# Cross attention with a head's split rows in one half of TensorE's array, and score tiles paired on opposite halves

## The edit

Each head gets its own half of the array's 128 rows: 48 rows of split pieces (`KS`) and 2 rows for the maximum (`KT`), at row 0 for even heads and row 64 for odd ones. The slab of keys shrinks from 16 heads to 8, and a pack is loaded by 12 transfers in place of 9. Score tiles run over heads first, with the parity swapped, so that a score tile and the transposed score tile behind it stand in opposite halves. The maximum is negated and split by VectorE while it is still per token (`split_maximum`), so one turn and one copy by ScalarE bring both parts. The value bias goes into the gated output bias before the loop (a product with the output weights), and the projected values are copied by ScalarE, not added to by VectorE. The banks are 3, 2 and 2 for scores, transposed scores and tasks; tasks at place A stand behind the value products. `PV_AT`, the place of the value products, and the order of the tasks are unchanged.

```diff
@@ -28,8 +28,11 @@
 PACKS = 4
 HP = HEADS // PACKS
 SLABS = HEADS // 2
-S_BANKS, T_BANKS, M_BANKS = 2, 2, 3
-A_AT, PV_AT = 1, 1
+S_BANKS, T_BANKS, M_BANKS = 3, 2, 2
+A_AT, PV_AT = 2, 1
+KP = P // 2
+KS = 3 * DK
+KT = KS + 2
 LN_EPS = 1e-5
 RMS_EPS = 1e-6
...
-        bv_sb = sb("bv", [P, D])
+        bv_sb = sb("bv", [P, DH])
+        bv_wide = sb("bv_wide", [P, DH, P])
...
-        k_slab = sb("k_slab", [P, HEADS, T], F32R)
+        k_slab = sb("k_slab", [P, SLABS, T], F32R)
...
-        m_hi = sb("m_hi", [HP, T], F32R)
-        m_lo = sb("m_lo", [HP, T], F32R)
+        m_tok = sb("m_tok", [P, QT, 2 * HP], F32R)
+        m_rows = sb("m_rows", [2 * HP, T], F32R)
...
+        def score_tile(i):
+
+            return i // HP, i % HP ^ 1
...
-                for r, ks in enumerate((k_hi, k_lo, k_hi)):
+
+                def spread(words, parts):
                     for a in range(2):
-                        lo = 32 * p + DK * a
-                        sp.dma_start(k_words[32 * r + DK * a:32 * r + DK * a + DK, HP * p + a:HP * p + HP:2, :],
-                                     ks[lo:lo + DK, :, :].bitcast(F32)).then_inc(pack_loaded[p], 16)
+                        for r, part in enumerate(parts):
+                            at, lo = KP * a + DK * r, 32 * p + DK * a
+                            sp.dma_start(words[at:at + DK, 2 * p:2 * p + 2, :], part[lo:lo + DK, :, :].bitcast(F32))\
+                              .then_inc(pack_loaded[p], 16)
+
+                spread(k_words, (k_hi, k_lo, k_hi))
                 if p == 0:
                     for split in (q_hi_ready, q_lo_ready):
                         sp.wait_ge(split, 2 * b + 2)
-                for r, qs in enumerate((q_hi, q_hi, q_lo)):
-                    sp.dma_start(q_words[32 * r:32 * r + 32, 2 * p:2 * p + 2, :], qs[32 * p:32 * p + 32, :, :].bitcast(F32))\
-                      .then_inc(pack_loaded[p], 16)
+                spread(q_words, (q_hi, q_hi, q_lo))
...
-                for r, m in ((96, m_hi), (98, m_lo)):
+                for a in range(2):
                     for i in range(2):
-                        sp.dma_start(q_words[r:r + 2, 2 * p + i, :], m[2 * i:2 * i + 2, :].bitcast(F32))\
+                        sp.dma_start(q_words[KP * a + KS:KP * a + KT, 2 * p + i, :], m_rows[2 * a + i::HP, :].bitcast(F32))\
                           .then_inc(m_loaded[p % 2], 16)
...
-                    act.mul(m_hi[:, :], bank(kind, i)[0:HP, :], -1.0).then_inc(m_hi_ready, 1)
+                    act.copy(m_rows[:, :], bank(kind, i)[0:2 * HP, :]).then_inc(m_ready, 1)
+                elif kind == "V":
+                    act.wait_ge(v_done, 2 * b + i + 1)
+                    if not first:
+                        act.wait_ge(v_ready, QT * b)
+                    act.copy(v_new[:, 2 * i:2 * i + 2, :].rearrange("p t d -> p (t d)"), bank(kind, i)).then_inc(v_new_ready, 1)
...
-                elif kind == "m":
-                    dve.wait_ge(m_hi_ready, b + 1)
-                    dve.scalar_tensor_tensor(out=m_lo[:, :], in0=bank(kind, i)[0:HP, :], scalar=-1.0,
-                                             in1=m_hi[:, :].bitcast(F32), op0=ALU.mult, op1=ALU.subtract)\
-                       .then_inc(m_lo_ready, 1)
-                elif kind == "V":
-                    dve.wait_ge(v_done, 2 * b + i + 1)
-                    if not first:
-                        dve.wait_ge(v_ready, QT * b)
-                    dve.tensor_tensor(v_new[:, 2 * i:2 * i + 2, :], bank(kind, i).rearrange("p (t d) -> p t d", d=D),
-                                      bv_sb[:, :].unsqueeze(1).broadcast_to([P, 2, D]), ALU.add).then_inc(v_new_ready, 1)
...
-            def row_maximum(n, par, c, t, first=False):
-                i = 4 * c + t
+            def row_maximum(n, par, i):
+                t, j = score_tile(i)
                 dve.wait_ge(s_ready, 16 * n + i + 1)
-                if i == 0 and not first:
-                    dve.wait_ge(m_turned, n - 1)
-                dve.tensor_reduce(row_max[:, par, t, c:c + 1], ps_s[:, i % S_BANKS, :], AX.X, ALU.max).then_inc(max_done, 1)
+                at = 2 * (j % 2) + j // 2
+                dve.tensor_reduce(row_max[:, par, t, at:at + 1], ps_s[:, i % S_BANKS, :], AX.X, ALU.max).then_inc(max_done, 1)
+
+            def split_maximum(n, par, first=False):
+
+                dve.wait_ge(max_done, 16 * n + 16)
+                if not first:
+                    dve.wait_ge(m_turned, n)
+                dve.tensor_scalar(m_tok[:, :, 0:HP], row_max[:, par, :, :], -1.0, None, ALU.mult).then_inc(m_split, 1)
+                dve.wait_ge(m_split, 2 * n + 1)
+                dve.scalar_tensor_tensor(out=m_tok[:, :, HP:2 * HP], in0=row_max[:, par, :, :], scalar=-1.0,
+                                         in1=m_tok[:, :, 0:HP].bitcast(F32), op0=ALU.mult, op1=ALU.subtract)\
+                   .then_inc(m_split, 1)
...
-                    for t in range(2, 2 + 2 * scores):
-                        row_maximum(4 * b + p + 2, p % 2, c, t)
+                    for h in range(2, 2 + 2 * scores):
+                        row_maximum(n, p % 2, HP * c + h)
+                    if scores and c == HP - 1:
+                        split_maximum(n, p % 2)
...
-            dve.tensor_copy(q_slab[:, :, :], key_init[:, 0:1, :].broadcast_to([P, SLABS, T])).then_inc(slabs_set, 1)
-            dve.tensor_copy(k_slab[:, 0::2, :], key_init[:, 0:1, :].broadcast_to([P, HEADS // 2, T])).then_inc(slabs_set, 1)
+            dve.tensor_copy(bv_wide[:, :, :], bv_sb[:, :].unsqueeze(2).broadcast_to([P, DH, P])).then_inc(gbo_step, 1)
...
+            dve.wait_ge(bv_done, 1)
+            dve.wait_ge(gbo_step, 2)
+            dve.scalar_tensor_tensor(out=gated_bo[:, :], in0=ps_o[:, 0:D], scalar=gate[:, 0:1], in1=gated_bo[:, :],
+                                     op0=ALU.mult, op1=ALU.add).then_inc(gbo_step, 1)
...
-                    pe.wait_ge(max_done, 16 * b + 16)
+                    pe.wait_ge(m_split, 2 * b + 2)
                     for t in range(QT):
-                        mm = pe.transpose(ps[0:HP, t * P:(t + 1) * P], row_max[:, (i + 1) % 2, t, :], ident[:, :])
+                        mm = pe.transpose(ps[0:2 * HP, t * P:(t + 1) * P], m_tok[:, t, :].bitcast(F32), ident[:, :])
...
-                pe.matmul(ps_s[:, i % S_BANKS, :], q_slab[0:96, 2 * p + c // 2, t * P:(t + 1) * P],
-                          k_slab[0:96, HP * p + c, :], start=True, stop=True).then_inc(s_ready, 1)
+                t, j = score_tile(i)
+                rows, slab = slice(KP * (j % 2), KP * (j % 2) + KS), 2 * p + j // 2
+                pe.matmul(ps_s[:, i % S_BANKS, :], q_slab[rows, slab, t * P:(t + 1) * P], k_slab[rows, slab, :],
+                          start=True, stop=True).then_inc(s_ready, 1)
...
-                pe.matmul(ps_t[:, i % T_BANKS, :], k_slab[0:100, HP * p + h, c * P:(c + 1) * P],
-                          q_slab[0:100, 2 * p + h // 2, :], start=True, stop=True).then_inc(st_ready, 1)
+                rows, slab = slice(KP * (h % 2), KP * (h % 2) + KT), 2 * p + h // 2
+                pe.matmul(ps_t[:, i % T_BANKS, :], k_slab[rows, slab, c * P:(c + 1) * P], q_slab[rows, slab, :],
+                          start=True, stop=True).then_inc(st_ready, 1)
...
-                        if scores:
-                            max_scores(n, sp_, c, h, sb_)
                         if h == A_AT:
                             for t in tasks(b, k, "A", first, last):
                                 task(*t, before(b, k, "A", *t[:2], first, last))
+                        if scores:
+                            max_scores(n, sp_, HP * c + h, sb_)
                         exp_scores(b, p, c, h, first)
...
+            pe.wait_ge(gbo_step, 1)
+            for h in range(DH):
+                mm = pe.matmul(ps_o[:, 0:D], bv_wide[:, h, :], wo_sb[:, h, :], start=(h == 0), stop=(h == DH - 1))
+            mm.then_inc(bv_done, 1)
```

More of the change, by code:

```diff
@@ L71, in cross_attention @@
         neg_half = sb("neg_half", [P, QT])
-        key_init = sb("key_init", [P, 2, T])
         xt = sb("xt", [P, QT, D])
@@ L111, in cross_attention @@
         gate_ready = sem("gate_ready")
-        gbo_ready = sem("gbo_ready")
-        slabs_set = sem("slabs_set")
+        bv_done = sem("bv_done")
+        gbo_step = sem("gbo_step")
         x_loaded = sem("x_loaded")
@@ L134, in cross_attention @@
         max_done = sem("max_done")
+        m_split = sem("m_split")
         m_turned = sem("m_turned")
-        m_hi_ready = sem("m_hi_ready")
-        m_lo_ready = sem("m_lo_ready")
+        m_ready = sem("m_ready")
         m_loaded = [sem(f"m_loaded{i}") for i in range(2)]
@@ L157, in one @@
             return ap[bass.ds(b, 1)].rearrange("o p t d -> p (o t) d")
-        PACK_LOAD = 9 * 16
+        PACK_LOAD = 12 * 16
         MAX_LOAD = 4 * 16
@@ L200, in freed @@
                     "O": [(o_normed, 4 * b + i + 1)], "T": [(oT_copied, 2 * b + i + 1)], "W": [(x1_ready, 2 * b + i + 1)],
```

(61 more changed lines are left out.)

## What the kernel has to compute

```python
def _L0_xattn_ref(q, k, v, Wq, bq, Wk, bk, Wv, bv, Wo, bo):     # 16 heads of 16, k = v = the context
    qh = (q @ Wq + bq).reshape(B, LQ, HEADS, D_K).transpose(0, 2, 1, 3)
    kh = (k @ Wk + bk).reshape(B, LKV, HEADS, D_K).transpose(0, 2, 1, 3)
    vh = (v @ Wv + bv).reshape(B, LKV, HEADS, D_K).transpose(0, 2, 1, 3)
    scores = jnp.einsum('bhqd,bhkd->bhqk', qh, kh) * scale
    attn = jax.nn.softmax(scores, axis=-1)
    out = jnp.einsum('bhqk,bhkd->bhqd', attn, vh)
    return out.transpose(0, 2, 1, 3).reshape(B, LQ, D_MODEL) @ Wo + bo
...
x = x + jnp.tanh(g_xattn[0]) * _L0_xattn_ref(_layernorm(x, axis=-1), ctx_512, ctx_512, ...)
x = x + jnp.tanh(g_ffn[0]) * _L0_ffn_ref(x, ...)
```

## Where the time went without the edit

| engine | 333 to 481 us | whole span |
|---|---|---|
| TensorE matmul | 142.21 | 1231.7 |
| TensorE weight load | 74.34 | 741.0 |
| VectorE | 111.52 | 848.0 |
| ScalarE | 91.12 | 639.3 |
| GpSimd | 13.61 | 306.6 |
| granted TensorE clock | 1.00 | |

### Its profile

The page is one execution under the profiler, slowest core; times in us unless marked ns, Lnnn a source line. Parts: engine busy times, 40 slices in busy tenths (PEclk is TensorE's granted clock), DMA queues, the critical chain, the costliest instruction groups (busy, mean ns, idle before and its releaser), DMA issues. The chain is left out here.

```text
span 1482.6 us, 22540 instructions
## 1 busy us (share of the span) xinstructions
PE 1231.7 (83%) x5988; PEld 741.0 (50%) x5989; DVE 848.0 (57%) x1840; ACT 639.3 (43%) x1307; POOL 306.6 (21%) x564
## 2 busy tenths in 40 slices
PE   4899999999999999736998998888954784999980
PEld 2444545454454544313454554445433663888870
DVE  4778777777777776124444344434117763666665
ACT  2266565656565665411333333343412342444430
POOL 1001010101010100050312202200002783444440
PEclk9699999999999999967999999999966897999995
DMA  4223232333333222043225414532229884333329
GB/s 114 59 44 80 58 80 59 79 66 79 69 78 79 57 57 54 26 133 86 59 84 144 134 63 118 157 84 74 93 70 293 277 282 123 98 103 96 97 85 340
DMA packets 123142, 156.82 MB, mean 106 GB/s; under 512 B 17872, under 2 KB 95440, under 8 KB 123088
## 3 DMA queue, kind: packets, MB, share of 16 engines
q1 hardware_dynamic: 114256, 133.94, 33.8%
q0 software_dynamic: 6528, 17.90, 3.2%
q10 hardware_dynamic: 2304, 4.33, 0.8%
HBM read 70.33 MB, written 45.30 MB: 78 GB/s over the span
## 5 line engine op out<-in xcount | busy, mean ns | idle before, releaser
L489 DVE TENSOR_REDUCE xa_row_max<-xa_ps_s 128x1 f32<-128x512 f32 x512 | 329.5, 685 | 139.9 <-PE xa_ps_s L600 138.8
L386 ACT ACTIVATE xa_probs<-xa_ps_t 128x512 f32<-128x512 f32 x512 | 285.1, 596 | 182.9 <-PE xa_ps_t L611 181.7
L600 PE MATMUL xa_ps_s<-xa_k_slab,xa_q_slab 96*128 96x512 f32 x512 | 247.6, 490 | 15.6 <-DVE xa_row_max L489 7.9
L611 PE MATMUL xa_ps_t<-xa_q_slab,xa_k_slab 100*128 100x512 f32 x512 | 210.6, 415 | 3.3 <-ACT xa_probs L386 3.3
L600 PEld LDWEIGHTS xa_ps_s<-xa_k_slab,xa_q_slab 96*128 96x128 f32 x512 | 99.9, 196 | 178.5 <-DVE xa_row_max L489 151.1
L623 PE MATMUL xa_ps_o<-xa_probs,xa_v_aug 128*32 128x512 f32 x1024 | 136.4, 605 | 1.1 <-ACT xa_probs L386 0.9
L1083 ACT ACTIVATE sa_probs<-sa_ps_t 128x512 f32<-128x512 f32 x128 | 74.2, 594 | 131.3 <-PE sa_ps_t L1291 131.1
L1166 DVE TENSOR_REDUCE sa_row_max<-sa_ps_s 128x1 f32<-128x512 f32 x128 | 83.4, 685 | 64.7 <-PE sa_ps_s L1281 63.9
L611 PEld LDWEIGHTS xa_ps_t<-xa_q_slab,xa_k_slab 100*128 100x128 f32 x512 | 97.3, 191 | 27.7 <-ACT xa_probs L386 15.2
L309 POOL TENSOR_TENSOR xa_tick<-xa_tick 128x1 f32<-128x1 f32 x40 | 7.7, 192 | 450.7 <-PE xa_ps_o L623 371.7
L963 POOL TENSOR_TENSOR sa_tick<-sa_tick 128x1 f32<-128x1 f32 x80 | 15.6, 200 | 376.4 <-ACT sa_squares L1047 256.0
(11 more groups left out here) (222 smaller groups left out, 2271.3 us busy)
## 6 DMA issues: line engine op xcount, KB each, us to landing
mo_x_rows<-rows_x_scratch SPq DMA_DIRECT2D x72, 129.0 KB, 2.1
xa_k_slab<-xa_k_hi SPq DMA_DIRECT2D x128, 64.0 KB, 2.4
xa_q_slab<-xa_q_hi SPq DMA_DIRECT2D x64, 128.0 KB, 2.3
mo_x_rows<-x_tok_scratch SPq DMA_DIRECT2D x16, 512.0 KB, 6.2
mo_stage<-in_w13T SPq DMA_DIRECT2D x9, 512.0 KB, 6.2
xa_xt<-in_x SPq DMA_DIRECT2D x8, 512.0 KB, 3.6
xa_k_slab<-xa_k_lo SPq DMA_DIRECT2D x64, 64.0 KB, 2.3
xa_q_slab<-xa_q_lo SPq DMA_DIRECT2D x32, 128.0 KB, 2.4
```

Of the source, the lines that this page charges most:

```text
L386: act.activation(probs[:, i % 8, :], ps_t[:, i % T_BANKS, :], ACT.Exp, scale=DK ** -0.5).then_inc(exp_done, 1)
L489: dve.tensor_reduce(row_max[:, par, t, c:c + 1], ps_s[:, i % S_BANKS, :], AX.X, ALU.max).then_inc(max_done, 1)
L600: pe.matmul(ps_s[:, i % S_BANKS, :], q_slab[0:96, 2 * p + c // 2, t * P:(t + 1) * P], k_slab[0:96, HP * p + c, :], start=True, stop=True). ...
L611: pe.matmul(ps_t[:, i % T_BANKS, :], k_slab[0:100, HP * p + h, c * P:(c + 1) * P], q_slab[0:100, 2 * p + h // 2, :], start=True, stop=True ...
```

## Forecast, written ahead of the run

It took TensorE to be the limit in cross attention (142 of 148 us busy), its waits shared with VectorE. Savings of 7, 2 and 2 us less 1 gave 10 a batch, 75 us over 7.5 batches: 1410 us, 1372 to 1460.

## Timing with the edit

New time over old: 1.0269, so slower.

The changed kernel takes 1530.79 us (median of four runs, 1520.84 to 1557.41) beside 1484.1 us for the kernel before, now of four runs as well. Its ratio to the kernel before is 1.0269, with a 95% interval of 1.0195 to 1.0342: some 40 us more. The forecast was 1410 us.

The account below looks back on a forecast made before the run.

Parts of the forecast that it names:

- its sum: Cross attention: the terms leave 10 us saved a batch, over 7.5 batches 75 us.
- the 0.40 assumed: TensorE in a plain step: a score pair in opposite halves overlaps and takes 0.40 us instead of 0.57.
- 0.7 saved in each of ten steps: Steps without side work, in a batch: from 3.54 to about 2.8 us each, 7 us saved.
- In the six steps with side work I expect half that: Steps of a batch with side work: half the plain step's saving each, 2 us in all.
- VectorE's pace: Plain step: a third score bank lets VectorE work through the value products, so the step lasts about 2.8 us.
- The net 2 us for VectorE's lighter work: VectorE, per batch: loses the maximum's low half (0.67 us four times) and bias add, gains eight tiny splits.
- The two task banks: Two working banks instead of three: TensorE waits for VectorE to empty one, some 1 us given back a batch.
- The strongest case for slower: Cross attention: no overlap, pair stays 0.57 us; banks and maximum's chain stall, 35 us: 1520 us; slower 0.04.

## Review

### Why the prediction was wrong

- **Main cause: two engines' orders of work that no longer agree.** The change moved one group of tasks on TensorE behind the value products and left ScalarE's order as it was, so ScalarE stood 1.92 us waiting for one of these tasks, with an exponential ready behind it. That alone, made in the kernel before by changing one number, cost 22.9 us (1505.96 against 1483.05 us); the whole change is slower by some 40 us. Putting ScalarE's order right took 12.5 us off the changed kernel (1525.83 to 1513.29 us) and 19.9 us off it with full rows (products over 96 and 100 rows again) and the old banks of 2, 2 and 3 (1515.75 to 1495.86 us). The step of the prediction that failed is its sum, which has no term for the move, though the description of the change names it; the two engines' orders were never laid side by side.
- **The second cause, of 15.2 us, is the clock, where a gain was forecast.** With ScalarE's order right and the old banks, half rows took 1511.02 us and full rows 1495.86. The overlap was real: where nothing waits a pair takes 0.35 us, better than the 0.40 assumed, and a batch at full clock took 68.98 us with halves and 71.54 with full rows. But with half-row products the clock fell to 0.50 in stretches: one batch took 77.00 us at a mean of 0.79, and the end of cross attention 145.77 us at 0.75, against 127.97 at 0.99 with full rows. The step that failed is the silent one that the clock would stay at the 1.00 of the trace before; the kernel before with half rows alone ran at a mean of 0.80 although TensorE was busy for 517.40 of 532 us.
- **The two causes don't add up.** With the old banks the order alone cost 19.9 us, the halves alone 15.2, and both together 22.1 (1495.86 to 1517.97 us). So in the changed kernel as it stands either one hides most of the other, and why is open.
- **"0.7 saved in each of ten steps" was mis-sized and miscounted.** The kernel's table of tasks has side work in ten of the 16 steps, so six are plain, and the prediction took it the other way round. The plain step went to 3.13 us, not 2.8, so 0.4 was saved in six steps of a batch: some 2.5 us, not 7. It didn't reach VectorE's pace because the two banks for transposed scores now ended the wait (0.25 us for an exponential in the step).
- **"In the six steps with side work I expect half that", a gain of 2 us, came out as a loss.** From one set of value products to the next, the stretches with tasks took 58.4 us of a batch, and 53.4 before. It wasn't the halves by themselves: with ScalarE's order right, the old banks and a full clock these stretches took 52.1 us with half rows and 53.8 with full ones. Part of the gain is paid back there, though, since a task among half-row products takes longer: 0.58 us from its transposes to the next score product, where it is 0.35 beside full rows. "Changing tiling mode (not just tile) drains the TensorE" is what the Trainium skill says in TensorEngine Tiling (Array Packing), Key Properties; the trace fits that, with 0.23 us for this task.
- **The net 2 us for VectorE's lighter work came to nothing.** VectorE wasn't what the batch waited for: it idled 22.4 us of a batch for score tiles, more than before. And the split of the maximum now stands before TensorE's transposes of it: with full rows and the old banks TensorE waited 1.8 us a batch for it, where it had waited 0.7. With halves, banks and ScalarE's order all put back, 11 us over the kernel before were left (1495.86 against 1484.44 us); how they divide was not tried.
- **The two task banks cost little, as forecast.** Their waits are plain (2.8 us in a batch), but giving the third bank back to the tasks brought 1.0 us with full rows (1516.79 to 1515.75 us), 2.3 us with halves and ScalarE's order right (1513.29 to 1511.02 us) and 7.9 us in the changed kernel itself (1525.83 to 1517.97 us), all within the noise.
- **The strongest case for slower came near by luck.** It said 1520 us, from these stalls and halves that don't overlap. The stalls are in the trace, for the banks and for the maximum, but the halves do overlap, and neither the orders nor the clock was in it.

From the changed kernel back to the one before, one part at a time: 12.5 us for ScalarE's order, 2.3 for the banks, 15.2 for the halves and 11.4 for the rest. That these make up the whole, 41.4 us, proves nothing, since each part starts where the last one ends. Taken in another order they are 7.9 for the banks, 2.2 for the halves, 19.9 for ScalarE's order and 11.4 for the rest. Each is good to some microseconds only: the interval of the whole, 0.0075 of 1484 us, is 11 us either way.

### What to carry to other kernels

When a change moves work in one engine's program, write the orders of all engines that share that work beside each other: an engine that takes its work in the order written stands at the first place where they disagree, and what is ready behind it waits too, as ScalarE's exponential did here for 1.92 us. Before counting on two products side by side in the array, ask what the granted clock will be with fewer rows in use, and what every switch between forms of product costs; run the smaller products alone first. A stall of under a microsecond can cost more than its length when the clock falls behind it: here 0.82 us of waiting, and then 0.87 us more for the next value products alone. And when two causes are found, try both together as well as each alone, because what they cost need not add up.

### What the runs showed of the hardware that was not expected

- In the kernel before with its score products cut to 48 and 50 rows, all in one half of the array and never side by side, the mean granted clock was 0.80 over 532 us, with TensorE busy for 517.40 of them, and 1.00 over the 61.5 us behind that, with 60.41 busy. Products over 96 and 100 rows in the same order held 1.00, with 502.42 of 525.70 us busy. The Trainium skill, in TensorE: Matmul & The Clock Gate, Part 1, has the clock set "based on how busy the PE has been recently"; by busy time the first stretch doesn't fit that, and the measurement decides.
- At the end of cross attention only transposed scores and value products are left. There the clock fell with half rows and stayed at 1.2 GHz (0.51 from 632 to 656 us in the changed kernel, behind 1.00 from 624 to 632), and with full rows it held 1.00 (632 to 643 us in the changed kernel with products over 96 and 100 rows). A step took 4.55 us at the low clock, 3.10 at the full one.
- With full rows too, stalls can bring the low clock: in the kernel before with the place of the tasks alone changed, waits of 0.82 and 1.16 us one after the other were followed by a granted clock of 0.50 and value products of 1.93 us. In the kernel before, a wait of 1.18 us at the same place, without the other, left the clock at 1.00.
